# Self-attention scores with one 64x128 stationary operand instead of two 64x64 ones, and transposes moved ahead of the early values

### What does this kernel compute?

```python
def _L0_attn_ref(x, Wq, bq, Wk, bk, Wv, bv, Wo, bo, sinks):  # B=32, S=128, H=64, HK=8, HD=64
    ...
    probs = jax.nn.softmax(logits, axis=-1)[..., :-1]
    o = jnp.einsum('bhqk,bhkd->bhqd', probs, v)
    o = o.transpose(0, 2, 1, 3).reshape(B, S, H * HD)
    return o @ Wo.T + bo
```

### Which lines change?

The stationary operand of mask, sinks and scores has 128 columns instead of 64: both groups a (the two output halves) come out of one matmul. For that the queries are stored so that the 128 columns of the two groups lie side by side, by a strided write in the copy of the projected queries. The bf16 identity gets a second diagonal in each direction, so that 64 rows of it copy the mask to both output halves. The sinks are split over 32-row groups: `ones` has ones in half of its columns for each group of 32 rows, and the table of sink terms is half as wide. Scores_done counts two instead of four per step. In a step of TensorE the transposes now follow the scores, and the early values stand between the transposes and the late values.

```diff
@@ -203,8 +203,8 @@
         bv = in_room(HK * HD)
         ln_g, ln_b = sb("ln_g", [128, DM]), sb("ln_b", [128, DM])
         mask = sb("mask", [128, 2 * HS], BF16)
-        ones = sb("ones", [128, HS], BF16)
-        sink_terms = sb("sink_terms", [128, NP * 4], BF16)
+        ones = sb("ones", [128, S], BF16)
+        sink_terms = sb("sink_terms", [128, NP * 2], BF16)
         xT = halves("xT", [128, 2, W2])
         kT = sb("kT", [128, 2, HK // 2 * W2])
         v = sb("v", [128, 2, PER * HK * HD])
@@ -231,7 +231,7 @@
         wk_loaded, wv_loaded, rows_loaded, w_wo = sem("wk_loaded"), sem("wv_loaded"), sem("rows_loaded"), sem("wo_loaded")
         w_rounded, w_split = sem("weights_rounded"), sem("weights_split")
         wq_loaded, x_loaded = [sem(f"wq_loaded{k}") for k in (0, 1, 2)], [sem(f"x_loaded{k}") for k in range(X_RING)]
-        mask_zero, mask_ready, ones_ready, bq_scaled = (sem(n) for n in ("mask_zero", "mask_ready", "ones_ready", "bq_scaled"))
+        mask_zero, mask_ready, ones_zero, ones_ready, bq_scaled = (sem(n) for n in ("mask_zero", "mask_ready", "ones_zero", "ones_ready", "bq_scaled"))
         sink_step, sinks_ready = sem("sink_step"), sem("sinks_ready")
         work_made, work_free = sem("work_made"), sem("work_free")
         xT_ready = sem("xT_ready")
@@ -396,7 +396,7 @@
                 sp.dma_start(bk[:, :], t["L0_attn_bkT"]).then_inc(rows_loaded, 16)
                 sp.dma_start(bq[:, :], t["L0_attn_bqT"]).then_inc(rows_loaded, 16)
                 sp.dma_start(wv_raw, t["L0_attn_WvT"]).then_inc(wv_loaded, 16)
-                sp.dma_start(res[:, 0:NP * 4], t["L0_attn_sinks_by_tile"]).then_inc(rows_loaded, 16)
+                sp.dma_start(res[:, 0:NP * 2], t["L0_attn_sinks_by_tile"]).then_inc(rows_loaded, 16)
                 sp.dma_start(bv[:, :], spread(t["L0_attn_bv"])).then_inc(rows_loaded, 16)
                 load_wq(1, 1, 2)
                 load_wq(2, 2, NP)
@@ -433,7 +433,11 @@
                     pool.affine_select(out=m, in_=m, compare_op=ALU.is_ge, fill=NEG, base=0,
                                        pattern=[[0, 2], [-1, HS]], channel_multiplier=1).then_inc(mask_ready, 1)
                     pool.wait_ge(mask_ready, r + 1)
-                pool.memset(ones[:, :], 1.0).then_inc(ones_ready, 1)
+
+                pool.memset(ones[:, :], 0.0).then_inc(ones_zero, 1)
+                pool.wait_ge(ones_zero, 1)
+                for j in range(4):
+                    pool.memset(ones[j * 32:(j + 1) * 32, j % 2 * HS:(j % 2 + 1) * HS], 1.0).then_inc(ones_ready, 1)
 
                 def finish(stage, blk, which):
 
@@ -570,7 +574,7 @@
 
                 def split_sinks():
 
-                    width = NP * 4
+                    width = NP * 2
                     raw, rest, low, kept = res[:, 0:width], n1[:, 0:width], n1[:, width:2 * width], nx[:, 0:width]
                     terms = [n1g[:, 0:width // 2].bitcast(BF16), n1g[:, width // 2:width].bitcast(BF16), n1g[:, width:3 * width // 2].bitcast(BF16)]
                     rows = xc[:, 0:3]
@@ -581,7 +585,9 @@
                         ins.then_inc(sink_step, 1)
                         dve.wait_ge(sink_step, n[0])
 
-                    done(dve.tensor_tensor(rows, g.ident[:, 0:3], g.ident[:, HS:HS + 3], ALU.add))
+                    done(dve.tensor_tensor(rows, g.ident[:, 0:3], g.ident[:, 32:35], ALU.add))
+                    for j in (2, 3):
+                        done(dve.tensor_tensor(rows, g.ident[:, 32 * j:32 * j + 3], rows, ALU.add))
                     done(dve.tensor_copy(terms[0], raw))
                     done(dve.tensor_tensor(rest, raw, terms[0], ALU.subtract))
                     done(dve.tensor_copy(terms[1], rest))
@@ -620,11 +626,14 @@
                     what = ("q", pair, n)
                     wait_made(dve, what)
                     ch = 4 * (pair % NP) + 2 * n
-                    add_column(qT[:, pair % 2, n * 2 * W2:(n + 1) * 2 * W2], what, bq[:, ch:ch + 2]).then_inc(work_free, 1)
+                    quarters = lambda ap: ap.rearrange("p (c h s) -> p c h s", c=2, s=HS)
+                    to = qT[:, pair % 2, :].rearrange("p (c h a s) -> p a c h s", c=2, a=2, s=HS)[:, n]
+                    bias = bq[:, ch:ch + 2].rearrange("p (c h a) -> p c h a", h=1, a=1).broadcast_to([128, 2, W2 // HS, HS])
+                    dve.tensor_tensor(to, quarters(bank_of(what)), bias, ALU.add).then_inc(work_free, 1)
 
                 def shifts(u):
                     par = u % 2
-                    dve.wait_ge(scores_done, 4 * (u + 1))
+                    dve.wait_ge(scores_done, 2 * (u + 1))
                     need(dve, ex_ready, 2 * (u - 1))
                     by_slot = lambda first: shift[:, par, first:first + 4].rearrange("p (k g) -> p k g", k=2)
                     dve.tensor_reduce(by_slot(0), score_tiles(u, LATE_SINK, L_W), X_AXIS, ALU.max, negate=True).then_inc(shift_ready, 1)
@@ -810,26 +819,23 @@
                         first, step = (HS, E_W) if pr == 0 else (R_W, L_W)
                         for r in (0, 1):
                             rows = slice(r * HD, (r + 1) * HD)
-                            for a in (0, 1):
-                                masked = tiles[r][a * HS:(a + 1) * HS, first:first + 2 * step].rearrange("p (h k) -> p h k", h=2)[:, :, 0:HS]
-                                pe.matmul(masked, g.ident_bf[rows, rows], mask[rows, :].rearrange("p (h k) -> p h k", h=2),
-                                          start=pr == 0, stop=False, skip_group_check=True)
+                            masked = tiles[r][:, first:first + 2 * step].rearrange("p (h k) -> p h k", h=2)[:, :, 0:HS]
+                            pe.matmul(masked, g.ident_bf[rows, :], mask[rows, :].rearrange("p (h k) -> p h k", h=2),
+                                      start=pr == 0, stop=False, skip_group_check=True)
                     for r in (0, 1):
                         rows = slice(r * HD, (r + 1) * HD)
-                        for a in (0, 1):
-                            at = (pair * 2 + a) * 2
-                            pe.matmul(tiles[r][a * HS:(a + 1) * HS, SINK[0]:SINK[1] + 1:SINK[1] - SINK[0]], ones[rows, :], sink_terms[rows, at:at + 2],
-                                      start=False, stop=True, skip_group_check=True)
+                        pe.matmul(tiles[r][:, SINK[0]:SINK[1] + 1:SINK[1] - SINK[0]], ones[rows, :], sink_terms[rows, pair * 2:pair * 2 + 2],
+                                  start=False, stop=True, skip_group_check=True)
                     for pr in (0, 1):
                         for half, first, width in ((1, LATE[pr], S), (0, EARLY[pr], HS)):
                             for r in (0, 1):
                                 rows = slice(r * HD, (r + 1) * HD)
-                                for a in (0, 1):
-                                    q_at, k_at = (2 * a + pr) * W2 + sq * S + half * HS, pair // 2 * W2 + sq * S
-                                    ins = pe.matmul(tiles[r][a * HS:(a + 1) * HS, first:first + width], qT[rows, u // 2 % 2, q_at:q_at + HS],
-                                                    kT[rows, blk % 2, k_at:k_at + width], start=False, stop=True, skip_group_check=True)
-                                    if pr == 1 and half == 0:
-                                        ins.then_inc(scores_done, 1)
+                                q_at, k_at = ((pr * PER + sq) * 2 + half) * S, pair // 2 * W2 + sq * S
+                                queries = qT[rows, u // 2 % 2, q_at:q_at + S]
+                                ins = pe.matmul(tiles[r][:, first:first + width], queries,
+                                                kT[rows, blk % 2, k_at:k_at + width], start=False, stop=True, skip_group_check=True)
+                                if pr == 1 and half == 0:
+                                    ins.then_inc(scores_done, 1)
 
                 def weigh_early(u):
 
@@ -922,7 +928,7 @@
                     project_v(0, n)
                 project_q(1, 0)
                 pe.wait_ge(mask_ready, 2)
-                pe.wait_ge(ones_ready, 1)
+                pe.wait_ge(ones_ready, 4)
                 pe.wait_ge(sinks_ready, 1)
                 for u in range(N + STEPS):
                     blk, i = divmod(u, STEPS)
@@ -930,11 +936,10 @@
                         score(u)
                     if u == T_LAG:
                         wait_freed(pe, ("v", 0, 0))
-                    if 0 <= u - V_LAG < N:
-                        weigh_early(u - V_LAG)
                     if 0 <= u - T_LAG < N:
                         transpose_probs(u - T_LAG)
                     if 0 <= u - V_LAG < N:
+                        weigh_early(u - V_LAG)
                         weigh_late(u - V_LAG)
                     what = other_work(u)
                     if what:
@@ -1083,6 +1088,11 @@
                 pool.affine_select(out=m[:, :], in_=m[:, :], compare_op=ALU.not_equal, fill=1.0, base=0,
```

(9 more changed lines are left out.)

### What did one profiled run look like?

How to read it: one execution, slowest core, us unless ns; L and a number is a source line. 1 busy time by engine, 2 the same in 40 slices (tenths; PEclk the granted TensorE clock), 3 DMA queues, 4 the chain that set the end, 5 groups by cost and what they waited for, 6 DMA issues and landing times. The chain is left out here.

```text
span 1657.1 us, 59961 instructions; the slowest of 8 cores (1637.0 to 1657.1 us)
## 1 busy us (share of the span) xinstructions
PE 1465.6 (88%) x23220; PEld 1158.4 (70%) x23220; DVE 1103.9 (67%) x2616; ACT 1088.8 (66%) x5234; POOL 932.6 (56%) x1399
## 2 busy tenths in 40 slices
PE   5889999999999999999999999998397696997693
PEld 4667777777777777777777777786165484886472
DVE  4668777787878787787877878786353342435455
ACT  3777887878878787887887878886163352333362
POOL 1456777767777677776777767777322232332040
PEclk7999999999999999999999999999698677798796
DMA  7000000000000000000000000000303500000000
GB/s 177 6 6 6 10 11 6 11 6 9 11 6 11 6 9 11 6 11 6 9 11 6 9 8 10 8 7 4 90 1 98 174 1 1 1 1 1 1 2 7
DMA packets 31817, 32.06 MB, mean 19 GB/s; under 512 B 6512, under 2 KB 26928, under 8 KB 31024
## 3 DMA queue, kind: packets, MB, share of 16 engines
q1 hardware_dynamic: 31536, 28.23, 6.3%
HBM read 23.76 MB, written 0.26 MB: 14 GB/s over the span
## 5 line engine op out<-in xcount | busy, mean ns | idle before, releaser
L523 ACT ACTIVATE room<-a_s,a_shift 128x129 f32<-128x129 f32 (+1 forms) x2048 | 678.0, 365 | 24.3 <-DVE a_shift L631 24.1
L476 POOL TENSOR_TENSOR room<-room,a_rden 128x516 f32<-128x516 f32 (+1 forms) x512 | 416.1, 834 | 321.9 <-DVE a_rden L637 321.9
L523 ACT ACTIVATION_READ_ACCUMULATOR room<-a_s,a_shift 128x1 f32 x2048 | 475.1, 232 | 0.0
L538 ACT ACTIVATE room<-a_pt 128x512 f32<-128x512 f32 (+1 forms) x257 | 153.1, 596 | 214.1 <-PE a_pt L862 213.0
L630 DVE TENSOR_REDUCE a_shift<-a_s 128x4 f32<-128x516 f32 x256 | 177.9, 695 | 85.8 <-PE a_s L829 82.6
L829 PE MATMUL a_s<-a_kT,a_qT 64*64 64x128 f32 (+1 forms) x8192 | 225.6, 249 | 0.0
L604 DVE TENSOR_TENSOR a_qT<-a_work,a_bq 128x512 f32<-128x512 f32 x254 | 174.5, 687 | 58.6 <-PE a_work L760 57.4
L760 PE MATMUL a_work<-a_xT_h,a_wq_h 128*128 128x256 f32 x508 | 166.6, 328 | 40.6 <-DVE a_xT_l L598 22.7
L486 POOL TENSOR_TENSOR a_oT_l<-room,a_oT_h 128x256 fp32r<-128x256 f32 x256 | 187.1, 731 | 20.4
L829 PEld LDWEIGHTS a_s<-a_kT,a_qT 64*64 64x64 f32 x8192 | 196.9, 136 | 0.0
L760 PEld LDWEIGHTS a_work<-a_xT_h,a_wq_h 128*128 128x128 f32 x508 | 95.9, 189 | 113.9 <-issue 56.9
(11 more groups left out here) (456 smaller groups left out, 3143.1 us busy)
## 6 DMA issues: line engine op xcount, KB each, us to landing
a_early_v<-a_v SPq DMA_DIRECT2D x64, 64.0 KB, 2.0
a_x<-x SPq DMA_DIRECT2D x16, 128.0 KB, 2.8
w_f_w<-L_ffn_w1T SPq DMA_DIRECT2D x1, 2048.0 KB, 10.1
w_f_w<-L_ffn_w3T SPq DMA_DIRECT2D x1, 2048.0 KB, 16.2
w_g_keys<-L_attn_keys SPq DMA_DIRECT2D x1, 2048.0 KB, 11.4
nx_all<-L_attn_WqT SPq DMA_DIRECT2D x1, 1536.0 KB, 14.0
room<-L_xattn_a_li_w SPq DMA_DIRECT2D x5, 256.0 KB, 6.1
nx_all<-L_attn_WqT SPq DMA_DIRECT2D x2, 256.0 KB, 6.6
```

Source lines behind the costliest of these rows:

```text
L476: ins = pool.tensor_tensor(tiles, tiles, rden[:, u % 2, seg:seg + 4].rearrange("p (h a) -> p h a", a=1).broadcast_to([128, 4, width]), ALU ...
L523: ins = act.activation(probs[:, u % P_RING, to:to + width], s[:, first:first + width], ACT.Exp, bias=shift[:, par, seg:seg + 1], accum_out ...
L538: act.activation(probsT[:, u % 2, 1, at], p_t[:, 1, at], ACT.Copy).then_inc(pt_copied[1], 1)
```

### How fast was the old version?

| | before |
|---|---|
| time, median of 3 runs | 1659.04 us (1657.81 to 1659.67) |
| span of the profiled execution, slowest core | 1657.1 us |
| spans of the 8 cores in it | 1637.0 to 1657.1 us |
| PE busy in the span | 1465.6 us (88%) |
| PE weight loads busy | 1158.4 us (70%) |
| DVE busy | 1103.9 us (67%) |
| ACT busy | 1088.8 us (66%) |
| POOL busy | 932.6 us (56%) |

### What happened to the run time?

The edit cost 3.8% of the run time.

The changed kernel takes 1721.74 us (median, 1720.48 to 1723.33) against 1658.42 us: 1.0382 times the time before, 95% interval 1.037 to 1.0395, so 63 us slower where 11 us faster was forecast.

The account below looks back on a forecast made before the run. The prediction took TensorE to be the limit in self-attention. Its terms were -10 (scores), -2 (order of the step) and +1 (set-up), in sum -11 us, giving 1648 us, range 1630 to 1670.

Parts of the forecast that it names:

- the floor of the scores: Mask, sinks and scores in a TensorE step: floor about 0.80 us against 0.86; expected gain 0.04 us a step, 10 us.
- The way to slower: 64x128 weight loads not hidden: 22 loads at 43 ns take 0.95 instead of 0.86 us, +23 us, 1682 us; slower 0.23.
- The order of the step: Early values and transposes exchanged: two of four tile shape changes become one-sided, perhaps 0.01 us a step, 2 us gained.
- PE sets the pace of the stage: Self-attention: TensorE is the limit, busy 195.1 of 200 us, against ACT 159.5 and DVE 160.1.
- a step's loss counts 256 times: Self-attention: what a step of PE loses or gains counts 256 times.
- The transposes, though earlier in the step: Transposes start some 0.2 us earlier; their waits for POOL's division are 1.6 us in the run; no new stall expected.
- VectorE's strided copy of the queries: Strided write of the queries on DVE: a fifth of the stage is slack, so it should cost nothing.
- 1 us of set-up: Set-up on POOL: adds about 1 us.
- the mask was taken to be at its floor: Mask in a TensorE step: its 0.13 us taken to be at its floor already.

### Why was the prediction wrong?

**The main cause.** The time went up because fp32 weight loads of 128 columns do not hide behind score matmuls of 64 streaming columns, and just not behind those of 128. A wave of loads takes 57 ns for 64 stationary columns, 84 for 96 and 112 for 128. Before, a wave of 64 or 128 streaming columns took 56 or 109 ns, at least about as long as its load of 57. After the change as many columns stream in each wave, but the loads set the pace: they start 112 ns apart, eight times a step. The scores of a step went from 0.70 to 0.92 us, in 256 steps 57 of the 63 us. Stationary operands of 96 columns in the changed kernel (on another chip; the scores of the last 32 query rows of each score tile left out) brought the scores to 0.80 us and the end of the attention 31 us forward. Doubling the columns that the early scores stream cost 50.7 us in the kernel before and 9.6 in the changed one, whose loads covered most of it.

**The step that failed was the floor of the scores.** The forecast let only streaming columns count, put the weight loads at nothing, and so took mask, sinks and scores to fall from 0.86 us towards a floor of 0.80, a gain of 0.04 us a step or 10 us. The number of loads was halved, but each takes twice as long, and two run side by side where four did before. So there are as many waves of loads as before, eight, and each takes 112 ns instead of 57. Mask, sinks and scores together grew by 0.20 us a step, 52 us (57 more for the scores, 5 less for mask and sinks). The floor needed, for each wave, the longer of stream and load. That gives for the new scores 8 x 0.112 = 0.90 us (measured 0.92) and for the old ones 4 x 0.109 + 4 x 0.057 = 0.66 (measured 0.70).

**The way to slower was named, but its price was taken from the wrong instruction.** The forecast gave slower a chance of 0.23, through 64x128 weight loads that are not hidden; it took 43 ns a load from the twelve transposes, which also have 64x128 operands, and came to 23 us. Two things were wrong in it. The 43 ns are 0.52 us shared out over twelve records, while the transposes start in pairs, 62 ns from pair to pair, since two loads run at once. And a load for a transpose is not the load of an fp32 matmul: in the kernel before a transpose's load of 128 columns took 138 ns in the mean, while an fp32 matmul's load of 128 columns (the choice of a core's own positions) took 190 and one of 64 columns 134. The last two stood in the groups of instructions by form of the kernel before and would have given the sign: 56 ns more for 64 more columns, as much again as the 56 ns in which a wave of 64 columns streams.

The Trainium skill, page "TensorE: Matmul & The Clock Gate", section "LDWEIGHTS (loading the stationary operand)", has it as a rule: a load takes its columns divided by 1.2 in nanoseconds, whatever the rows; an estimate worked out from it is 53 ns for 64 columns and 107 for 128. The trace agrees with it within 7% for fp32 matmuls (57 and 112 ns from load to load), and not for the fp32 transposes, whose pairs start every 62 ns with 128 stationary columns; there the measurement decides.

**The order of the step was forecast to gain 2 us, and it did not.** In the whole change the early values and transposes together cost 2 us more than before, and some 7 us more are lost in front of the next mask (below). That the new order came out that near to free depends on the other part of the change. Moving the transposes ahead of the early values alone made the kernel 45.4 us slower. It adds a fifth change of tile shape to a step: 0.10 us more from the scores to what follows, 0.06 more for the early values, whose first loads start with their matmuls (both at 485.38 in one step) instead of 0.06 us ahead of them (488.07 and 488.13 in a step of the kernel before), and 0.04 more in front of the mask. With 64x128 scores the transposes have the same shape as the scores, and the same order saves 24.5 us (1746.2 to 1721.7). The Trainium skill, page "TensorEngine Tiling (Array Packing)", section "Key Properties", says that a change of tiling mode, unlike a change of tile, drains the engine. The trace agrees in that the start behind such a change comes about 0.10 us later, in both directions tried (64x64 to 64x128: 0.10; 64x128 to 64x64: 0.09).

**What was left out: a second chain now just binds.** ScalarE copies the transposes and early values and then does the exponentials that free the first score bank. The end of those exponentials in ScalarE's timeline, with PE's last projection matmul and next mask, in the kernel before:

```profile
490.77 0.22 ACT L523 ACTIVATION_READ_ACCUMULATOR room<-a_s,a_shift 128x1 f32 x1
490.96 0.28 PE L889 MATMUL a_py<-a_oT_h,a_wo_l 128*128 128x256 f32 x1
491.17 0.31 PE L815 MATMUL a_s<-a_mask,ident_bf 64*64 64x128 bf16 x8
```

and after:

```profile
485.59 0.22 ACT L527 ACTIVATION_READ_ACCUMULATOR room<-a_s,a_shift 128x1 f32 x1
485.70 0.28 PE L895 MATMUL a_py<-a_oT_h,a_wo_l 128*128 128x256 f32 x1
485.96 0.29 PE L823 MATMUL a_s<-a_mask,ident_bf 64*128 64x128 bf16 x4
```

Before, ScalarE was done at 490.99, 0.03 after the last projection matmul had started, and the mask came 0.21 after that start. After, ScalarE was done at 485.81, 0.11 after that start, and the mask came 0.26 after it. From the fifth step on, the mask starts more than 0.25 us behind that last projection matmul in 46% of the steps, before in 4%. This is 0.027 us a step in the mean, 7 us in all. The kernel before with the transposes moved ahead shows 0.04 us more in the median from the first projection matmul to the next mask, as the changed kernel does; the changed kernel with the old order does not. The pages of both kernels show what ScalarE's copies wait for, first before, then after:

```profile
L538 ACT ACTIVATE room<-a_pt 128x512 f32<-128x512 f32 (+1 forms) x257 | 153.1, 596 | 214.1 <-PE a_pt L862 213.0
L542 ACT ACTIVATE room<-a_pt 128x512 f32<-128x512 f32 (+1 forms) x257 | 153.3, 596 | 274.5 <-PE a_pt L855 273.3
```

They waited 213 us for the transposes (L862) and now wait 273 us for the early values (L855), which come last of the two. That this delays the mask was read from the traces and not tried by itself.

**What was right.** PE sets the pace of the stage, and a step's loss counts 256 times. The transposes, though earlier in the step, wait 2.0 us in the whole run (1.6 before). VectorE's strided copy of the queries takes 687 ns, as before. The first mask starts at 22.9 us instead of 22.3 in the mean of the eight cores, where 1 us of set-up was said; single cores lie as far as 3 us apart, so this is weak. Mask and sinks, in bf16 with 128 stationary columns, take 0.020 us a step less, although the mask was taken to be at its floor: there the loads stay short (94 ns for one of the mask's, against 104 with 64 columns).

### What carries over to other kernels?

For small matmuls on TensorE, compare for each wave the load with the stream: in fp32 about 0.87 ns for each stationary column (112 for 128) against 0.85 ns for each streaming column (109 for 128), and the larger of the two is the pace. Putting two 64x64 tiles into one 64x128 halves the instructions and doubles each fp32 load, so it costs time wherever fewer columns stream than stand in the weights. Even with 128 streaming in every wave the scores took 0.97 us against 0.90; more than 128 were not tried. Price a load from the same kind of instruction (not fp32 matmuls from transposes), and judge a new order inside a step by the changes of tile shape that it makes: the same exchange cost 45 us with one shape of its neighbours and gave back 25 with the other.

### What did the runs show of the hardware?

- Tiles load their weights side by side: four fp32 tiles of 64x64 in 57 ns, two of 64x96 in 84, two of 64x128 in 112. The columns of one tile count, not the sum over the tiles (256, 192 and 256).
- Loads of an fp32 transpose with 128 stationary columns keep a pace almost twice that of an fp32 matmul: pairs start every 62 ns, against 112. A transpose also leaves one record where an fp32 matmul leaves two.
- A change of tile shape between 64x64 and 64x128 costs about 0.10 us, and 0.05 more where two fp32 waves of 64x64 follow, whose first loads start with their matmuls instead of 0.06 us ahead (0.16 from the first wave to the second instead of 0.11).
